# Graph attention layer: the first stage's projections reworked and interleaved with the sort from its early phases

### What is the reference?

```python
def reference(x, src, dst, ...):
    deg = maximum(segment_sum(ones, dst, 3125), 1.0)
    h = maximum(_layernorm(x), 0.0)
    q = (h @ Wq + bq).reshape(3125, 64, 8)
    k = (h @ Wk + bk).reshape(3125, 64, 8)
    scores = einsum('edh,edh->eh', q[src], k[dst])      # 50000 edges, 8 heads
    attn = softmax of scores over the edges of one src node
    out = segment_sum(attn[:, None, :] * k[dst], src, 3125)
    x = x + out.reshape(3125, 512) @ Wo + bo
    h = maximum(_layernorm(x), 0.0)
    agg = segment_sum(h[src], dst, 3125) / deg[:, None]
    return x + h @ W1.T + b1 + agg @ W2.T + b2
```

### What was edited?

The row tiles of x are loaded and normalized in five groups of five, so that tile 0 can be made in phase 6 of the sort. PE adds the biases by one more matmul per product, of a 33-row tile that holds each bias in two parts. DVE no longer adds biases nor casts q: ACT copies k out of PSUM and casts the first two parts of q, DVE subtracts the first part from PSUM (`q_rest`) and makes the third part of the tile before (`third_part`). 26 slots for this stand in the sort, from phase 6 on; the last comes after the sort's steps. `chunk_tables(0)` moves ahead of the last phase but one. ACT makes 20 of its 50 counting passes (`count_sides`) at the start and 3 in each of the tiles 0 to 9. The buffers keep their number, and `store_qk` (a store of tile t, a wait for it, then `out_free`) is as before.

```diff
+        XG = 5
+        XT = NW // XG
+        COUNTED = 20
+        ROW_SPLIT = [(0, 112), (112, WIN)]
...
-        QK_TURNS = NW - 3
+        QK_TURNS = [NW - 3, NW - 2]
...
 
         @block.sync
         def _(sp):
+            for k, n in enumerate(("bq", "bk")):
+                sp.dma_start(bias[k][0:BR, :], io[n].partition_broadcast(BR)).then_inc(bias_in, 16)
             for b in range(2):
                 sp.dma_start(ends[:, b, :], io["src" if b == 0 else "dst"].rearrange("(p i) -> p i", i=EI)).then_inc(ends_in, 16)
-            sp.dma_start(x_sb[:, :, :], io["x"].rearrange("(t p) d -> p t d", p=WIN)).then_inc(x_in, 16)
+
+            def load_x_group(n):
+                tab = io["x"].rearrange("(t p) d -> p t d", p=WIN)[:, n * XT:(n + 1) * XT, :]
+                for p0, p1 in ROW_SPLIT:
+                    sp.dma_start(x_sb[p0:p1, n * XT:(n + 1) * XT, :], tab[p0:p1, :, :]).then_inc(x_in[n], 16)
+            load_x_group(0)
             for k, n in enumerate(("Wq", "Wk")):
                 sp.dma_start(w_sb[:, k, :, :], io[n].rearrange("(c p) d -> p c d", p=128)).then_inc(w_in, 16)
-            for k, n in enumerate(("bq", "bk")):
-                sp.dma_start(bias[k][:, :], io[n].partition_broadcast(WIN)).then_inc(bias_in, 16)
+            for n in range(1, XG):
+                load_x_group(n)
 
             def store_qk(t, b, i):
...
-
-                act.wait_ge(var_ready, first)
-                act.activation(rstd[:, :], rstd[:, :], ACT.Sqrt).then_inc(std_ready, 1)
-                act.wait_ge(norm_ready, first)
+            def norm(n):
+
+                group = rstd[:, n * XT:(n + 1) * XT]
+                act.wait_ge(var_ready, n + 1)
+                act.activation(group, group, ACT.Sqrt).then_inc(std_ready, 1)
+                act.wait_ge(norm_ready, n + 1)
...
-            act.wait_ge(endf_ready, 1)
...
+            act.wait_ge(bias_in, 32)
+            for k in range(2):
+                act.activation(bias_row[:, k, :], bias[k][0:BR, :], ACT.Copy).then_inc(bias_parts, 1)
...
+            def count_sides(k):
+
+                for _ in range(k):
+                    n = next(counts)
                     if n >= SIDES:
                         act.wait_ge(side_done, n - SIDES + 1)
-                    act.activation(sides[:, n % SIDES, :], endf[:, j, :], ACT.Sign, bias=edge[0:EP, w:w + 1], accum_out=cnt[:, j, w:w + 1]).then_inc(side_done, 1)
...
+                    act.activation(sides[:, n % SIDES, :], endf[:, n // NW, :], ACT.Sign, bias=edge[0:EP, n % NW:n % NW + 1],
+                                   accum_out=cnt[:, n // NW, n % NW:n % NW + 1]).then_inc(side_done, 1)
+
+            act.wait_ge(endf_ready, 1)
+            count_sides(COUNTED)
...
+            def second_part(t):
+
+                act.wait_ge(rest_ready, t + 1)
+                act.activation(q_parts[:, t % 2, 1, :], nout[:, t % 2, 0, :], ACT.Copy).then_inc(part_ready[1], 1)
+
+            norm(0)
+            row(0)
+            cols(0)
+            row(1)
+            for t in range(NW):
+                if (t + 4) % XT == 0 and t + 4 < NW:
+                    norm((t + 4) // XT)
+                if t + 1 < NW:
+                    cols(t + 1)
+                if t + 2 < NW:
+                    row(t + 2)
+                act.wait_ge(s1["out_free"], t + 1)
+                act.wait_ge(s1["k_ready"], t + 1)
+                act.activation(nout[:, t % 2, 1, :], wide[t % 2][0:WIN, D:2 * D], ACT.Copy)
+                act.wait_ge(s1["sum_ready"], t + 1)
+                act.activation(q_parts[:, t % 2, 0, :], wide[t % 2][0:WIN, 0:D], ACT.Copy).then_inc(part_ready[0], 1)
+                if t < (2 * NW - COUNTED) // 3:
+                    count_sides(3)
+                if t > 0:
+                    second_part(t - 1)
+            second_part(NW - 1)
...
-            totals()
...
-            def qk(t, b, i):
-                pe.wait_ge(s1["col_ready"], t + 1)
-                pe.wait_ge(s1["sum_free"], t + 1)
-                product(wide[b][0:WIN, 0:D], b, 0)
-                product(wide[b][0:WIN, D:2 * D], b, 1).then_inc(s1["sum_ready"], 1)
+            def with_bias(t, k):
+
+                out = wide[t % 2][0:WIN, k * D:(k + 1) * D]
+                product(out, t % 2, k, stop=False)
+                return pe.matmul(out, ones_row[:, 0:WIN], bias_row[:, k, :], start=False, stop=True)
+
+            pe.wait_ge(bias_parts, 4)
...
-                if t >= QK_TURNS:
-                    if t == QK_TURNS:
+                if t in QK_TURNS:
+                    if t == QK_TURNS[0]:
                         pe.wait_ge(tot_free, 1)
-                    turn_keys(t - QK_TURNS)
-                qk(t, t % 2, t // 2)
-            turn_keys(NW - QK_TURNS)
+                    turn_keys(t - QK_TURNS[0])
+                pe.wait_ge(s1["col_ready"], t + 1)
+                if t >= 2:
+                    pe.wait_ge(rest_ready, t - 1)
+                with_bias(t, 1).then_inc(s1["k_ready"], 1)
+                with_bias(t, 0).then_inc(s1["sum_ready"], 1)
+                if t == (2 * NW - COUNTED) // 3 + 1:
+                    totals()
+            for n in range(len(QK_TURNS), 4):
+                turn_keys(n)
...
-                for t in range(NW):
+                dve.wait_ge(x_in[n], 16 * len(ROW_SPLIT))
+                for t in range(n * XT, (n + 1) * XT):
+                    dve.bn_stats(stats[:, t, :], x_sb[:, t, :]).then_inc(s1["step"], 1)
+                dve.wait_ge(s1["step"], (n + 1) * XT)
+                for t in range(n * XT, (n + 1) * XT):
                     last = dve.bn_aggr(mv[:, t, :], stats[:, t, :])
                 then(last)
-                dve.tensor_scalar(rstd[:, :], mv[:, :, 1], EPS, None, ALU.add).then_inc(var_ready, 1)
-                dve.wait_ge(std_ready, n)
-                then(dve.reciprocal(rstd[:, :], rstd[:, :]))
-                dve.scalar_tensor_tensor(shift[:, :], mv[:, :, 0], -1.0, rstd[:, :], ALU.mult, ALU.mult).then_inc(norm_ready, 1)
+                group = slice(n * XT, (n + 1) * XT)
+                dve.tensor_scalar(rstd[:, group], mv[:, group, 1], EPS, None, ALU.add).then_inc(var_ready, 1)
+
+            def normed(n):
+
+                group = slice(n * XT, (n + 1) * XT)
+                dve.wait_ge(std_ready, n + 1)
+                then(dve.reciprocal(rstd[:, group], rstd[:, group]))
+                dve.scalar_tensor_tensor(shift[:, group], mv[:, group, 0], -1.0, rstd[:, group], ALU.mult, ALU.mult).then_inc(norm_ready, 1)
...
                 dve.scalar_tensor_tensor(key[0:EP, j, 0, 0:EI], endf[:, j, :], float(2 ** SHIFT), endf[:, 1 - j, :], ALU.mult, ALU.add).then_inc(key_step[j], 1)
+            then(dve.tensor_copy(ones_row[:, :], zero[0:BR, 0:1].to_broadcast([BR, 128])))
+            for p in (0, BR - 1):
+                then(dve.tensor_scalar(ones_row[p:p + 1, :], ones_row[p:p + 1, :].bitcast(F32), 1.0, None, ALU.add))
+            dve.wait_ge(bias_parts, 2)
+            for k in range(2):
+                dve.tensor_tensor(bias_row[BR - 1:BR, k, :], bias[k][BR - 1:BR, :], bias_row[BR - 1:BR, k, :].bitcast(F32), ALU.subtract).then_inc(bias_parts, 1)
...
-            for k in range(1, CB - 1):
-                inner_phase(k)
-            dve.wait_ge(x_in, 16)
-            with dve.Fori(0, NW) as t:
-                dve.bn_stats(stats[:, bass.ds(t, 1), :].rearrange("p a k -> p (a k)"),
-                             x_sb[:, bass.ds(t, 1), :].rearrange("p a d -> p (a d)")).then_inc(s1["step"], 1)
-            dve.wait_ge(s1["step"], NW)
-            moments(1)
-            find_totals()
-            inner_phase(CB - 1)
...
-            def exact_steps(part, value, rest):
-
-                return (lambda: dve.tensor_copy(part(0), value),
-                        lambda: dve.tensor_tensor(part(1), value, part(0), ALU.subtract),
-                        lambda: dve.tensor_tensor(rest, value, part(0), ALU.subtract),
-                        lambda: dve.tensor_tensor(part(2), rest, part(1), ALU.subtract))
...
-            def qk(t, b, i):
-                dve.wait_ge(s1["sum_ready"], t + 1)
-                dve.wait_ge(s1["out_free"], t + 1)
-                st = Steps(s1["q_step"], t, 6)
-                q = nout[:, b, 0, :]
-                st.mark(dve.tensor_tensor(q, wide[b][0:WIN, 0:D], bias[0][:, :], ALU.add))
-                st.then(dve.tensor_tensor(nout[:, b, 1, :], wide[b][0:WIN, D:2 * D], bias[1][:, :], ALU.add))
-                dve.sem_inc(s1["sum_free"], 1)
-                exact_parts(st, lambda k: q_parts[:, b, k, :], q, q)
-                st.end()
-                dve.sem_inc(s1["out_ready"], 1)
+            def q_rest(t):
+
+                dve.wait_ge(part_ready[0], t + 1)
+                dve.tensor_tensor(nout[:, t % 2, 0, :], wide[t % 2][0:WIN, 0:D], q_parts[:, t % 2, 0, :], ALU.subtract).then_inc(rest_ready, 1)
+
+            def third_part(t):
+
+                dve.wait_ge(part_ready[1], t + 1)
```

(158 more changed lines are left out.)

### What does the profiler show before the change?

How to read it: one execution, slowest core, us unless ns; L and a number is a source line. 1 busy time by engine, 2 the same in 40 slices (tenths; PEclk the granted TensorE clock), 3 DMA queues, 4 the chain that set the end, 5 groups by cost and what they waited for, 6 DMA issues and landing times.

```text
span 2091.2 us, 24030 instructions
## 1 busy us (share of the span) xinstructions
PE 1651.3 (79%) x5635; PEld 954.5 (46%) x5635; DVE 1428.0 (68%) x2720; ACT 949.0 (45%) x3673; POOL 1144.8 (55%) x1322
## 2 busy tenths in 40 slices
PE   0388883078888888888888884776699999999998
PEld 0133331056666666666666653332344444444443
DVE  9899997788889888898988881444434444333441
ACT  6111110349999999999999992222000000000000
POOL 2000000278878887788878750000677777777772
PEclk9999996589999999999999997999799999999999
DMA  3222212264656656565565621333677777777773
GB/s 127 54 63 72 65 59 88 77 191 133 192 160 181 168 164 196 153 186 169 162 184 163 193 84 46 118 118 123 189 222 211 216 209 211 206 212 211 213 203 100
DMA packets 129603, 318.42 MB, mean 152 GB/s; under 512 B 38127, under 2 KB 38377, under 8 KB 129447
## 3 DMA queue, kind: packets, MB, share of 16 engines
q0 software_dynamic: 70240, 229.93, 38.3%
q1 hardware_dynamic: 59206, 86.80, 13.5%
HBM read 280.81 MB, written 35.86 MB: 151 GB/s over the span
## 4 chain that ended last, share of the span: by engine, by line
PE 33%; DVE 29%; DMA 19%; issue 13%; SPq 2%; DVEq 1%; ACT 0%; another core or an unknown queue 0%; POOL 0%; PEld 0%; POOLq 0%; ACTq 0%
PE sums L710 10%; PE wide L738 8%; DMA nodes<-x 7%; PE wide L666 7%; PE sums L801 6%; DMA node<-h2tab 6%; DMA out<-node 5%; DVE arena L940 4%; DVE arena L939 4%; DVE nodes L1228 2%; DVE nodes L1174 1%; DVE nodes L1219 1%; DVE node L1117 1%; DVE q_win L1035 1%; DVE q_win L1033 1%
## 5 line engine op out<-in xcount | busy, mean ns | idle before, releaser
L534 ACT ACTIVATE nodes<-arena,nodes 128x64 f32<-128x64 f32 x2840 | 682.7, 332 | 0.0
L449 POOL DMA_INDIRECT arena<-h2tab,idx x425 | 447.8, 1054 | 144.7 <-issue 133.8
L449 POOL DMA_INDIRECT arena<-ktab,idx x425 | 422.5, 994 | 185.4 <-issue 115.1
L666 PE MATMUL wide<-w_sb,node 128*125 128x512 f32 x1000 | 479.0, 629 | 39.4 <-DVEq L1051 36.6
L710 PE MATMUL sums<-nodes,oh 128*125 128x260 f32 x1768 | 462.4, 404 | 40.9 <-DVE nodes L1174 40.9
L710 PEld LDWEIGHTS sums<-nodes,oh 128*125 128x125 f32 x1768 | 338.7, 196 | 116.4 <-DVE nodes L1174 52.5
L801 PE MATMUL sums<-arena,oh 128*125 128x512 f32 x850 | 374.5, 599 | 7.5 <-DMA arena<-h2tab,idx 7.5
L738 PE MATMUL wide<-q_win,node 125*128 125x512 bf16 x1275 | 311.8, 382 | 8.8 <-issue 8.8
L666 PEld LDWEIGHTS wide<-w_sb,node 128*125 128x125 f32 x1000 | 193.6, 200 | 271.4 <-issue 255.5
L614 ACT ACTIVATE node<-wide 128x500 f32<-128x500 f32 x51 | 29.1, 586 | 590.2 <-PE wide L787 590.1
L1219 DVE TENSOR_TENSOR nodes<-wide,arena 128x1024 f32<-128x1024 f32 (+1 forms) x225 | 258.7, 1159 | 12.8 <-PE wide L738 12.1
(11 more groups left out here) (185 smaller groups left out, 1237.0 us busy)
## 6 DMA issues: line engine op xcount, KB each, us to landing
node<-node_tab SPq DMA_DIRECT2D x27, 531.2 KB
q_win<-qtab SPq DMA_DIRECT2D x26, 375.0 KB
qtab<-q_win SPq DMA_DIRECT2D x25, 375.0 KB
arena<-ktab,idx POOLq DMA_INDIRECT x425, 5.6
arena<-h2tab,idx POOLq DMA_INDIRECT x425, 4.7
node<-h2tab SPq DMA_DIRECT2D x26, 250.0 KB
nodes<-x SPq DMA_DIRECT2D x1, 6250.0 KB
ktab<-node SPq DMA_DIRECT2D x25, 250.0 KB
```

The source lines that it names most:

```text
L449: gp.indirect_dma_start(rows[:, b, t, :], None, tab, bass.IndirectOffsetOnAxis(ap=idx[:, b, t:t + 1], axis=0)).then_inc(s["rows_in"][b][PA ...
L534: last = act.activation(msgs[:, t, h // HH, h % HH * DH:(h % HH + 1) * DH], rows[:, 1 - b, t, h * DH:(h + 1) * DH], ACT.Copy, scale=den_in ...
L666: last = pe.matmul(out, ncol[:, b, c, :], w_sb[:, w, c, :], start=start and c == 0, stop=stop and c == KC - 1)
```

### How long did it take before?

| | before |
|---|---|
| median of 3 runs | 2088.74 us (2083.97 to 2089.77) |
| the profiled execution | 2093.12 us, its span 2091.2 us |
| DVE busy, 0 to 100, 100 to 200, 200 to 300, 300 to 400 us | 88.85, 91.38, 91.28, 81.32 us |
| PE busy in the same stretches | 17.49, 82.69, 82.93, 28.05 us |
| PE's granted clock in them (share of full) | 1.00, 0.93, 0.93, 0.65 |
| first instruction of DVE on tile 0, last on tile 24 | 107.54 us, 349.64 us |
| sort's last cast ends, chunk tables of the first sort made | 374.5 us, 393.4 us |
| SP issues the table's store, the first chunk's load | 393.50 us, 396.24 us |
| DVE's wait for that chunk's node row | 9.3 us, to 404.9 us |
| weights Wo and W1T of the next stage: issue, to landing | 358.36 and 358.81 us, 5.3 and 8.1 us |

### Faster or slower?

Change in run time: +1.3%.

The changed kernel takes 2116.25 us (median of 9 runs, 2109.51 to 2127.06) against 2089.08 us of the kernel before (median of 10 runs, 2083.97 to 2092.62 us but for one of 2771.55 us, which the ratio leaves out); the ratio is 1.0134, with a 95% interval of 1.0114 to 1.0154. It is slower by some 28 us.

The account below looks back on a forecast made before the run. VectorE bounded the first stage before; after, a closed loop around each store would. Slots of 13.1 and 11.2 us put the sort's end near 418 us and attention 30 to 40 us later: 2118 us, range 2080 to 2138.

Parts of the forecast that it names:

- VectorE is relieved, some 77 us of its stream: First stage: two bias adds, a cast and one subtraction leave each tile, so VectorE's own work falls by some 77 us.
- closed loop of store, two copies and two subtractions: First stage, each slot: 8.3 us of store, ScalarE copies, VectorE subtractions and semaphores follow one another, about 11.2 us.
- Three counting passes stand in it in tiles 2 to 9, 13.1 us: Tiles 2 to 9: three ScalarE passes of 0.61 us each lengthen the wait per slot from about 11.2 to 13.1 us.
- TensorE is not the limit: First stage: TensorE needs some 8.5 us per tile and does not set the pace.
- The sort ends near 418 us: End of the first stage: near 418 us, against 374.5 us plus 18 us of chunk tables before.
- Slot 1: Early in the sort, the second place for a tile's work: expected near 75 us.
- two groups of moments: Pauses between the tiles' slots for the row tiles' statistics: 8 us in all, on the way to slot 21 near 322 us.
- What lies behind slot 21: From near 322 us: chunk tables, about 9 us for tile 23's product, about 5 for tile 24's store, last phases.
- The last store, the weights' load and the table's store: Before the first chunk's load: tile 24's store takes 8.3 us, the weights' load and the table's store 9 us.
- Attention starts 30 to 40 us later: Stage after the sort: starts 30 to 40 us later than before, while the later stages keep their time.
- The other side, about 2045 us: Store lands sooner or loop is looser: sort ends near 320 us, kernel about 2045 us; chance of over 0.3% faster 0.17.

### Why was the prediction right?

The main cause of the 28 us is a dependency, not work. The store of a tile holds one of two output buffers from the signal to the landing, and the change moved the last part of a tile into the next tile's slot. The copy of k of tile t needs the store of tile t-2 landed, and that store now starts only in slot t-1. With a third buffer and nothing else changed, the kernel took 2052.4 us, a ratio of 0.9851 to the kernel before, where the changed kernel has 1.0134 (some 2113 us on the chip of these runs). The second cause is the tail: of the 29.0 us by which attention starts later, 15.2 lie behind the sort, and with the last tile's third part made early alone the load came 13.5 us sooner.

- *VectorE is relieved, some 77 us of its stream.* Right. Its operations on q and k fell from 96.4 to 34.4 us busy in 25 tiles, and the short waits between dependent steps (some 20 us before) went too, 82 us together. That VectorE bounds the stage before was the right starting point, and it stops doing so after.
- *The gain is lost in a closed loop of store, two copies and two subtractions.* Right; the chain of waits shows exactly this ring. It was sized at 11.2 us and measured 10.6 to 10.7 us: 0.3 us for the first issue, 7.7 us from the second issue to the landing, 1.1 us for the two copies, 1.3 us for the subtractions and some 0.2 us of signals. The forecast took 8.3 us for the store, which is the distance of two store starts before; the store itself is 8.1 us.
- *Three counting passes stand in it in tiles 2 to 9, 13.1 us.* Right, measured 12.4 us. The passes bring in 1.8 us and the cast of q's second part behind them 0.5 us, and take out q's rest, 0.7 us, which runs beside them. With the passes moved behind that cast, stores 1 to 3 started 10.64 us apart.
- *TensorE is not the limit.* Right for the changed kernel: it waits 91.5 us for the row tiles. With the third buffer it comes close to one: busy 50.0 of 50 us at 8.5 us per tile.
- *The sort ends near 418 us.* Measured 407.2 us. Slot 1 was put near 75 us and its store started at 67.0 us, 8 us earlier. The 20 turns behind it were put at 247.2 us and took 246.0 us, but by two errors that cancel: the loops were over-sized by some 12 us, and the pauses outside them, put at 8 us for two groups of moments, measured 19.3 us (246.0 us less 8 turns of 12.39 and 12 of 10.63 us), 14.1 us of it in the three turns in which a group's statistics or scales are made. What lies behind slot 21 was put at 96 us and took 94.2 us.
- *The last store, the weights' load and the table's store come behind the sort.* Right: put at 17.3 us, and the first load is issued 18.1 us behind the last cast. The last store's flight took 9.1 us and the table's 0.4 KB, issued right behind 2 MB of weights, 6.7 us. With the last tile's third part made early, the first load came 5.9 us behind the cast.
- *Attention starts 30 to 40 us later.* Measured 29.0 us, and 25.5 us in the span.
- *The other side, about 2045 us, if VectorE's work set the pace.* This is what the ring hid: with a third buffer, the passes moved behind the cast of q's second part and the last slot early, the kernel took 2037.5 us.

That the total of 2118 us came within 2 us is in part luck. Its own terms, 418 us for the sort's end, 8.3 us for the last store and 9 us for weights and table, put the first load at 435.3 us against 396.2 us before, 39 us later, and so the kernel near 2128 us, 12 us above the measured time. The stated total lies 10 us below that sum, and below even its own 30 to 40 us on top of 2089 us, with no reason given. The mechanism does not hang on this: each ring was forecast to within 0.7 us and the tail to within 1 us.

The store's flight decided the case. The Trainium skill (DMA: Bandwidth & Descriptors, Anatomy of one DMA — SWDGE (gpsimd) path) prices a transfer at about 2 us fixed plus its bytes at 436 GB/s, fitted on transfers that GpSimd issues. By it, an estimate, the 640,000 bytes of both stores would take 3.5 us. The traces have 7.7 us behind the second issue, before and after, with the 16 DMA engines 26 to 33% busy within one flight (before, 221 to 227 us), and the measurement decides. By that estimate the ring would be near 6.4 us, below TensorE's 8.5 us, and would not bind.

The traces hold a hint that none of these runs followed up. Before, x came as one transfer of 125 rows, and from 10 to 45 us, where it flew with little else, the DMA share was 0.33 at 127 GB/s. The change loads x in pieces of 112 and 13 rows, several of them in flight at once, and from 24 to 40 us the engines were busy throughout (share 1.03 and more in the view) at 184 to 224 GB/s. The loads of Wo and W1T, 128 rows, reached 0.95 at 353 GB/s (before, 361 to 366 us). The stores of q and k are still whole tiles of 125 rows, and though two of them fly at once the share stays near 0.3. So the row count of a transfer goes with the share of engines that it uses, and a store split like x might fly for a shorter time; this is argued, not shown.

What stays open: what the flight of 625 KB would take with its rows split, or with two stores in flight, was not tried; nor was the third part made in its own tile's slot with two buffers.

### What carries over to other kernels?

Before work is taken off the busy engine, write down the ring that each buffer makes: who fills it, who empties it, how long it is held, and in which slot each part is made. Moving the last part of a tile one slot later costs a buffer, even where every engine does less; here one more buffer was the remedy; making all parts of a tile in one slot may open the ring too, but was not run. Read the length of the flight from a trace, and add what can stand between two slots: here 19.3 us of pauses came on top of the rings. Work that is merely nearby (counting passes, weights' loads, a table of 0.4 KB) must stand outside such a ring and outside the queue's tail.

### What did the runs show of the hardware that was not expected?

- A small store issued behind large loads took far longer. The table's 0.4 KB landed in 1.1 us when nothing flew beside it (before, 393.50 us), and in 6.7 us when issued right behind 2 MB of weights (after, 416.93 us).
- Stores that fly together lengthen each other. The two stores of the sorted keys, 256 KB each, took 8.8 us to land (median) with the last tile's 625 KB issued 0.7 us before them, and 3.5 us with that store done early; the last tile's own flight was 9.1 us in place of 7.7 us.
- TensorE's granted clock was lower where it had gaps. In the changed kernel, 100 to 150 us, it was busy 35.6 us at a mean granted clock of 0.88, and the eight matmul instructions of the first product after an idle time took 5.3 us at 106.57 us, 6.2 us at 122.30 us and 3.6 us at 136.34 us. With the third buffer it was busy all 50 us at the full level (1.00, 2.4 GHz) and the same eight took 3.6 us each time. Over the stage the same 400 matmul instructions took 202.8 us with two buffers and 191.0 us with three. This lay on the chain of waits only at tile 23 (350 to 359 us), where the first eight took 4.8 us.
- A bias added by one matmul of a 33-row tile took 0.49 us, against 0.68 us for the addition on VectorE before: cheap where TensorE has room.
